# The input row's load one row earlier in SyncE's slot, and an exponential ahead of a copy on ScalarE

**Profile.** One profiled execution on the slowest core, in us unless ns is written; L12 is line 12 of the kernel. 1 busy time (PEld: TensorE's weight loads), 2 busy tenths in 40 slices (PEclk: granted clock), 3 DMA queues, 4 the chain that ended last, 5 costly groups with the idle time before them and its releaser, 6 DMA issues.

```text
span 543.5 us, 22259 instructions
## 1 busy us (share of the span) xinstructions
PE 424.4 (78%) x8675; PEld 292.1 (54%) x8675; DVE 376.2 (69%) x1104; ACT 356.7 (66%) x777; POOL 329.8 (61%) x490
## 2 busy tenths in 40 slices
PE   2317879698888879889797979699798978888862
PEld 1114556465655656556564656466565656565541
DVE  5604647687877787858686867768585868888552
ACT  3212458487877777858685867768585867777762
POOL 8565616476766675748577756737486757522343
PEclk9997569899998998979898979989797989999995
DMA  2068463726666465563647354654637363530000
GB/s 82 15 121 134 90 120 71 130 49 111 106 110 111 82 115 96 109 110 87 119 87 122 71 112 84 115 90 103 111 80 128 63 122 69 108 84 14 24 21 19
DMA packets 49495, 48.82 MB, mean 90 GB/s; under 512 B 9840, under 2 KB 43120, under 8 KB 49392
## 3 DMA queue, kind: packets, MB, share of 16 engines
q1 hardware_dynamic: 49392, 47.41, 46.2%
HBM read 30.08 MB, written 16.78 MB: 86 GB/s over the span
## 4 chain that ended last, share of the span: by engine, by line
PE 26%; DMA 19%; SPq 15%; DVE 8%; issue 5%; ACT 4%; POOL 1%; ACTq 0%; POOLq 0%; DVEq 0%
DMA x_in<-in_L_attn_x 12%; DMA scratch<-parts 7%; PE ps_v L432 6%; SPq L317 5%; SPq L306 5%; PE ps_s L346 4%; SPq L292 4%; PE ps_a L510 3%; PE ps_o L502 3%; ACT probs_x L571 3%; DVE nmax L773 3%; PE ps_o L533 2%; PE ps_t L369 2%; PE ps_o L524 1%; PE ps_s L361 1%
## 5 line engine op out<-in xcount | busy, mean ns | idle before, releaser
L571 ACT ACTIVATE probs_x<-ps_t 128x512 f32<-128x512 f32 x256 | 149.0, 598 | 52.5 <-PE ps_t L384 50.8
L346 PE MATMUL ps_s<-qk_st 48*64 48x128 bf16 (+3 forms) x2048 | 136.5, 251 | 24.1 <-ACT probs_x L571 18.0
L369 PE MATMUL ps_t<-qk_st 50*64 50x128 bf16 (+3 forms) x2048 | 135.4, 246 | 3.9 <-issue 2.9
L346 PEld LDWEIGHTS ps_s<-qk_st 48*64 48x64 bf16 x2048 | 72.7, 112 | 77.3 <-issue 32.7
L776 DVE TENSOR_REDUCE nmax<-ps_s 128x2 f32<-128x512 f32 x128 | 83.2, 672 | 10.1 <-PE ps_s L361 10.0
L780 DVE TENSOR_REDUCE nmax<-ps_s 128x2 f32<-128x384 f32 x128 | 70.9, 554 | 24.9 <-PE ps_s L361 22.2
L361 PE MATMUL ps_s<-mask_s,ident_b 64*64 64x256 bf16 (+1 forms) x640 | 86.0, 267 | 0.0
L384 PE MATMUL ps_t<-mask_t,ident_b 64*64 64x256 bf16 (+1 forms) x640 | 83.9, 260 | 0.0
L432 PE MATMUL ps_v<-probs_x,v_st 128*32 128x256 f32 (+2 forms) x1536 | 82.4, 318 | 0.1
L960 POOL TENSOR_TENSOR parts<-rest,parts 128x512 bf16<-128x512 f32 x32 | 37.0, 1158 | 68.3 <-ACT parts L637 68.3
L369 PEld LDWEIGHTS ps_t<-qk_st 50*64 50x64 bf16 x2048 | 70.1, 110 | 7.7 <-issue 4.5
(11 more groups left out here) (91 smaller groups left out, 957.2 us busy)
## 6 DMA issues: line engine op xcount, KB each, us to landing
qk_st<-scratch SPq DMA_DIRECT2D x64, 192.0 KB
qk_st<-scratch SPq DMA_DIRECT2D x64, 128.0 KB
scratch<-parts SPq DMA_DIRECT2D x96, 64.0 KB, 2.4
scratch<-parts SPq DMA_DIRECT2D x32, 192.0 KB, 2.9
x_in<-in_L_attn_x SPq DMA_DIRECT2D x32, 128.0 KB, 6.6
qk_st<-scratch SPq DMA_DIRECT2D x64, 64.0 KB
out<-y_out SPq DMA_DIRECT2D x32, 128.0 KB, 2.6
qk_st<-nmax_t SPq DMA_DIRECT2D x128, 4.0 KB
```

Of the source, the lines that this page charges most:

```text
L346: nc.tensor.matmul(bank[64 * c:64 * c + 64, col:col + w], q_st[rows, n.w, 4 * c + a, KB * b:KB * b + KB], k_st[rows, n.w, 4 * c + a, 0:w], ...
L369: nc.tensor.matmul(bank[64 * c:64 * c + 64, col:col + w], k_st[rows, n.w, 4 * c + a, KB * b:KB * b + KB], q_st[rows, n.w, 4 * c + a, KB * ...
L571: nc.scalar.activation(probs_of(n, k), ps_t[k % len(ps_t)][:, :], ACT.Exp, scale=1.0 / math.sqrt(DH)).then_inc(probs_ready, 1)
```

**Starting point.**

- time, median of 3 runs: 545.44 us (541.01 to 548.12)
- the profiled execution: its time, its span: 545.29 us, 543.5 us
- TensorE matmul busy: 424.4 us (78%)
- VectorE busy: 376.2 us (69%)
- ScalarE busy: 356.7 us (66%)
- GpSimd busy: 329.8 us (61%)
- mean granted clock: 0.908
- chain that ended last: DMA of the input row: 12% of the span
- chain that ended last: SyncE issuing: 15% of the span
- input row's DMA, issue to landing, median: 6.6 us

**Reference program.**

```python
x = L0_attn_x                                   # (32, 256, 128) f32
x = layernorm(x + attn(x, w_qkv, w_o, log_scale))
x = layernorm(x + ffn(x, weight, bias))

# attn: 16 heads of 8; q and k rotated by angles pos * freq * exp(log_scale)
scores = einsum('bhqd,bhkd->bhqk', q, k) / sqrt(8)
attn = softmax(where(causal, scores, -inf))
out = einsum('bhqk,bhkd->bhqd', attn, v) -> (b, n, 128) @ w_o

# ffn: x and weight in blocks of 32, each rounded to FP6 (E2M3) with the block's scale
out = (xq * xs) @ (wq * ws).T + bias
```

**Patch.** On SyncE the load of input row b+7 moves from the end of slot b to its start. On ScalarE exponential 7 of row b-1 moves ahead of the copy of the turned `xd` of row b-3. Nothing else differs.

```diff
             def slot(b):
+                n = b + 7
+                if n.here:
+                    if n.after(R):
+                        sp.wait_ge(x_turned, n.count(1, 1 - R))
+                    if n.after(X):
+                        sp.wait_ge(z1_ready, n.count(1, 1 - X))
+                    sp.dma_start(x_in[:, n.x, :, :], x_v[n.c]).then_inc(s_xin[n.r], 16)
                 n = b + 1
                 if n.here:
                     sp.wait_ge(max_ready, n.count(1, 1))
...
                             sp.dma_start(qk_st[start:start + rows, n.w].rearrange("p j a n -> p (j a n)"),
                                          split_pairs(n, d, s)).then_inc(s_stk[n.r], 16)
-                n = b + 7
-                if n.here:
-                    if n.after(R):
-                        sp.wait_ge(x_turned, n.count(1, 1 - R))
-                    if n.after(X):
-                        sp.wait_ge(z1_ready, n.count(1, 1 - X))
-                    sp.dma_start(x_in[:, n.x, :, :], x_v[n.c]).then_inc(s_xin[n.r], 16)
...
+                E(b - 1, 7)
                 n = b - 3
                 if n.here:
                     act.wait_ge(xd_turned, n.count(1, 1))
                     if n.after(1):
                         act.wait_ge(f_made, n.count(1, 0))
                     nc.scalar.activation(xd_t[:, :], ps_o[:, 0:N], ACT.Copy).then_inc(xd_t_ready, 1)
-                E(b - 1, 7)
                 E(b - 1, 8, 9)
```

**Effect.** The kernel now needs 10.7% less time.

The kernel after takes 488.03 us, median of 4 runs (483.32 to 496.04), beside 544.98 us before (4 runs): a ratio of 0.893, 95% interval 0.883 to 0.903. It is 57 us faster.

A forecast was written before the change was run, and what follows sets the result against it. TensorE runs the slot order, held longest by the input row. Terms of 41 + 27 + 15 = 83 us would give 462 us; as other engines used the stalls to catch up, about 57 of 545 us: 488 us, range 472 to 512.

The forecast's parts named there:

- TensorE's waits for the input row's DMA: Steady part: transposes wait 52.8 us, 17 times, for the input row's load; about 41 us of it should go.
- 14 us more: SyncE's load of the input row: issued at almost the same moment for a row wanted one slot later, some 14 us.
- the low clock: TensorE behind input-row stalls: about 3.4 us at 1.2 GHz, 1.7 us of work lost each; 16 stalls, up to 27 us.
- the longest wait: TensorE's input-row transposes: the longest wait, 11.8 us, was said to belong to the first load, which the change doesn't touch.
- Exponential 7: ScalarE: it runs during TensorE's value products and xd transposes; of 18.0 us of waits, 0.6 a row, some 15 should go.
- its sum of 83 us: Whole kernel: 41 + 27 + 15 us, cut to about 57 us, 12.6 us a row for 14.6 over some 28 rows.
- The rival: SyncE's queue: row maxima or stacks hold TensorE instead, with as many stalls; about 537 us; no chance of its own given.

**Why the prediction was right in its direction and size, and where it was wrong.**

**The main cause: the input row came late and no longer does.** The prediction said that TensorE's waits for the input row's DMA would go. In the kernel before they were 52.8 us, 17 waits, after it one of 2.0 us. With the load's move alone the kernel took 498.4 us (489.1 to 506.6), a ratio of 0.914, where the whole change gave 0.893. With the load moved only ahead of the stack loads, in its old slot, it took 488.7 us, ratio 0.912. So it is the 2 to 4 us of lateness in about every second row that made the stall, and any place that takes them away is enough.

**How much earlier.** The prediction gave the load 14 us more, a whole row of before. The last row's load used to go out 6.6 us ahead of its transposes, which had by then waited 2.7 us for it, so 3.9 us before it was wanted; now it goes out 15.9 us before. That is 12.0 us more, a row of now, as the rows themselves became shorter. Landing takes 6.4 us, so 2.5 us more would have been enough.

**The clock.** The prediction counted 27 us for the low clock, 1.7 us of lost work behind each of 16 stalls. That it is paid in time was shown by a kernel with the old order and 26 extra matmuls of 1.12 us, run just ahead of the wait: its waits became shorter and it took 530.0 us where before took 546.8, ratio 0.983. How much it is can be read from TensorE's busy time, as the same matmuls last longer at the low clock. The 23 rows from the ninth row's transposes to the last row's, in the kernel before, in the one with the load moved only ahead of the stack loads, and in the kernel after (length; busy of PE, PEld, DVE, ACT, POOL; clock, DMA share, GB/s):

```profile
101.88:443.63 341.75, 292.32 (x6234) 201.92 (x6234) 257.55 (x759) 250.24 (x550) 227.31 (x344) 0.92 0.54 100
```
```profile
87.06:382.79 295.73, 273.45 (x6238) 190.73 (x6234) 258.13 (x760) 246.88 (x551) 226.95 (x345) 1.00 0.57 117
```
```profile
88.47:393.79 305.32, 282.28 (x6238) 197.37 (x6234) 258.48 (x760) 247.03 (x551) 227.21 (x345) 0.96 0.59 112
```

Without the stalls and at the full clock the stretch is 46.0 us shorter. Of that 27 us are less idleness, about the 28.2 us of its 12 waits for the input row, and 18.9 us are shorter matmuls. So the mechanism is right and the term was some 19 us where 27 were counted. In the profiled execution of the kernel after only 10.0 us of it came, since the clock fell behind other stops there. The mean clock of a whole run would say more, (1 - 0.908) x 543.5 = 50 us, but it also counts time in which TensorE waits: one run of the kernel before took 541.95 us at a mean clock of 0.904, another 544.49 us at 0.940. While the pipeline filled, the low clock cost nothing that shows: from 47.57 to 78.29 us it was 0.50 in the kernel before and 0.97 in the kernel with the extra matmuls, the first of which ran at 70.6 us, and yet the sixth row's transposes began at 59.50 and 59.18 us and the seventh's at 73.46 and 74.46 us. The Trainium skill, "TensorE: Matmul & The Clock Gate", section "HAM oscillation — how this bites in real kernels", describes a kernel whose every DMA wait makes the matmuls behind it start at the low clock. The traces here agree for most waits (2.36 us of waiting, then a granted clock of 0.50 from 264 to 266 us) and not for all (2.13 us of waiting up to 130.53 us, then 1.00).

**A wrong step: the longest wait.** The prediction took the longest wait, 11.8 us, for that of the first load and left it out of the 41 us. It is the fourth row's. In the kernel before TensorE's transposes of that row start at 38.27 us; in the kernel after they start at 30.44 us and wait 3.95 us, for ScalarE:

```profile
38.27 0.69 PE L493 MATMUL ps_a<-cst,x_in 128*128 128x128 f32 x2 [11.78 <-DMA x_in<-in_L_attn_x]
```
```profile
30.44 0.66 PE L493 MATMUL ps_a<-cst,x_in 128*128 128x128 f32 x2 [3.95 <-ACT qk_a L611]
```

While the pipeline fills, SyncE used to hold the fourth load behind row 0's parts and stacks, till 31.15 us; now four loads go out between 3.54 and 7.76 us. That is 7.8 us by the fourth row, which the prediction's sum left out, and 13.4 us by the ninth (101.88 to 88.47 us), where the stalls between them are gone too. From there to the last row's transposes 36.4 us more were won (443.63 - 101.88 = 341.75 us against 393.79 - 88.47 = 305.32), and behind them nothing: 99.9 us before, 100.5 after.

**Exponential 7 was over-sized.** The prediction counted some 15 us of the 18.0 us that TensorE waits for it. In the kernel after the wait is 6.4 us; by itself the new order gave a ratio of 0.990, about 5 us (11 us between the medians); and a row without any stop takes 12.30 us with it and 12.61 us without, 0.31 us or 10 us in 32 rows. The mechanism is right, and the term was 5 to 11 us where 15 were counted. Under a stall of the input row it is worth less, as the stall ends when the DMA does.

**What was given back.** The prediction cut its sum of 83 us to 57 us, since the other engines had used the stalls to catch up, and put a row at 12.6 us. A row without a stop takes 12.30 us, in which TensorE's matmuls are busy 11.83 us, VectorE 11.11 and ScalarE 10.69. So the limit is TensorE's own work with VectorE close behind it, a little lower than predicted. But not all rows are like that: from the ninth to the last they take 305.32 / 23 = 13.27 us on the mean in the profiled execution. That 488.03 us meets the predicted 488 us is thus a sum of misses that cancel: the fill won more, the clock and the exponential less, the undisturbed row is shorter, and stops of TensorE (below) took the rest.

**The rival.** The prediction's strongest way to the other side was that row maxima or stacks would take the input row's place as what TensorE waits for, at 537 us. In the kernel after TensorE never waits for the row maxima, and for the stacks 3.8 us in two waits, both while the pipeline fills.

**What to carry to other kernels.**

Look at when a transfer is issued and what is queued ahead of it, not only at how long it takes: this load needed 3.0 us in front of the stack loads and 6.6 us behind them, and a few microseconds earlier did as much as a whole slot earlier. Count a stall of TensorE with the stretch of low clock behind it, which here added some 19 us of longer matmuls to 28 us of waits. Do not read that cost from the mean clock, which also falls while the engine waits. A wait in the fill of a pipeline deserves the same reading as one in its steady part: ask which row it belongs to before it is left out.

**What the runs showed of the hardware.**

Useless work made the kernel faster: 29 us of extra matmuls (26 x 1.12) in front of a wait gave a ratio of 0.983.

The length of a wait alone doesn't say whether the clock falls. In the kernel before, the clock stayed at 1.00 behind a wait of 2.13 us that ended at 130.53 us, and fell to 0.50 behind one of 1.88 us that ended at 203.13 us.

TensorE at times stops in the middle of a unit for over a microsecond with no releaser in the trace, and the clock falls behind a long one. Of such stops over 0.8 us between 90 and 450 us the profiled execution of the kernel after has 9 with 15.7 us in all, the kernel before 3 with 3.7 us, the kernel with the load moved to the start of the slot alone 3 with 3.2 us, that with the load in mid-slot 2 with 2.9 us, that with exponential 7 moved alone 2 with 4.1 us, and that with the extra matmuls 4 with 7.1 us. The longest, in the kernel after, and the clock of the 4 us around it:

```profile
102.47 0.37 PE L346 MATMUL ps_s<-qk_st 48*64 48x256 bf16 x1 [3.73 <-issue]
```
```profile
100.00:104.00 4.00, 1.52 (x27) 1.13 (x26) 1.01 (x2) 0.60 (x1) 3.04 (x4) 0.50 0.57 104
```

There is one trace of each kernel, so it is not shown that such stops make the spread of the kernel after from 483 to 496 us, at clocks from 0.967 to 0.946. What causes them wasn't tried and stays open.
